# A ring of eight group buffers in place of four, input tiles and normalised rows in one memory, SiLU of the channels gathered

### Which function is being tuned?

```python
# E = 1024 channels, N = 16 states, TR = 128, K = 4 taps
proj = jnp.einsum('blh,he->bel', input_states, W_in)
hidden, gate = jnp.split(proj, 2, axis=1)
x = lax.conv_general_dilated(hidden, conv_kernel, ...)[..., :l]
hidden = jax.nn.silu(x + conv_bias[None, :, None])
ssm_p = jnp.einsum('ble,ed->bld', hs_ble, W_x)
dt, Bm, Cm = jnp.split(ssm_p, [TR, TR + N], axis=-1)
dts = jax.nn.softplus(jnp.einsum('blr,re->ble', dt, W_dt) + b_dt)
dA = jnp.exp(dts[..., None] * A[None, None])
dBu = dts[..., None] * Bm[:, :, None, :] * hs_ble[..., None]
state = a * state + bu                      # scanned over the 1024 tokens
y = jnp.einsum('ben,bn->be', state, c)
y = (scan_out + hidden * D[None, :, None]) * jax.nn.silu(gate)
return jnp.einsum('bel,eh->blh', y, W_out)
# then x1 = x + _layernorm(mixer), xf = _layernorm(x1), experts on xf, out = x1 + _layernorm(experts)
```

### What does the change do?

The ring of `h_buf` has eight buffers. The rows of `xf` lie in the memory of the input tiles `x_in`, and `bc_t` in that of `x1`; waits are added so that each use follows the last of the other. The transposed rows are copied out of PSUM in slot 8j + 17 in place of 8j + 16, and zeros are stored from `xft`. The SiLU of the eight channel blocks stands in slots 39, 39, 39, 39, 42, 46, 49, 53 in place of 19, 24, 29, 34, 39, 44, 49, 54; that of the gates stays in 39, 42, 46, 49, 53, 56, 60, 63. The slots of both that coincide share one pair of table loads.

```diff
-RING = 4
+RING = 8
@@
-SILU = [s + 7 for s in PROJECT]
+SILU = [39, 39, 39, 39, 42, 46, 49, 53]
@@ mixer
-        bc_t = sb("bc_t", [2 * N, CH])
@@
-        xf = sb("xf", [P, TT, H])
+        bc_t = x1[0:2 * N, :]
+        xf = x_in
@@ load_x(ch, j), SyncE
                 if j == 0:
                     sp.wait_ge(t_ln1, ch.tile(0))
+                    apart(sp)
+                    sp.wait_ge(s_xf_out, ch.at(16 * TT, -2 * 16 * TT))
+                    apart(sp)
+                    sp.wait_ge(t_xft, ch.at(TT, -2 * TT))
+                    apart(sp)
@@ zero_slots(u), ScalarE
-                act.dma_start(zero_rows[u], xf[:, 0, :]...
+                act.dma_start(zero_rows[u], xft[:]...
@@ ScalarE
+            def all_turned(ch):
+                return min(ch.at(TT, 3 * TT), NCHUNK * TT) if isinstance(ch.pair, int) else ch.at(TT, 3 * TT)
@@ bc_copy(ch)
                 act.wait_ge(s_bc_out, ch.at(16, 0))
+                act.wait_ge(s_x1_out, ch.at(16 * TT, -16 * TT))
+                act.wait_ge(a_c, ch.at(2 * TT, -2 * TT))
@@ finish_xf(ch, j)
                 if j == 0:
-                    act.wait_ge(s_xf_out, ch.at(16 * TT, 0))
-                    act.wait_ge(s_zero, 16 * ET)
+                    act.wait_ge(t_ln1, all_turned(ch))
@@ xft_copy(ch, j)
+                if j == 0:
+                    act.wait_ge(s_zero, 16 * ET)
@@ slot(now, ready, done)
-                            if s == 8 * j + 16:
+                            if s == 8 * j + 17:
                                 xft_copy(done, j)
```

More of the change, by code:

```diff
@@ L128, in sandwich @@
     with ExitStack() as outer:
-        keep_w = outer.enter_context(nc.sbuf_tensor("route_w", [P, NTILE, TOPK], F32))
-        keep_slot = outer.enter_context(nc.sbuf_tensor("route_slot", [P, NTILE, TOPK], I32))
         ident = outer.enter_context(nc.sbuf_tensor("ident", [P, P], F32))
@@ L133, in sandwich @@
         mixer(nc, ident, eps, x, wpack, w_x, wgate, params, w_dt, w_out, xe_d, x1_d, xf_d, xft_d, bc_d)
-        tail(nc, keep_w, keep_slot, ident, eps, sup_t, sdown_t, gate_t, bias_bc, wexp, out,
+        tail(nc, ident, eps, sup_t, sdown_t, gate_t, bias_bc, wexp, out,
              xe_d, ye_d, x1_d, xf_d, xft_d)
@@ L428, in _ @@
             step(nc.gpsimd.memset(ident[:], 0.0))
-            step(nc.gpsimd.memset(xf[:, 0, :], 0.0))
+            step(nc.gpsimd.memset(xft[:], 0.0))
             pool.wait_ge(g_setup, 2)
@@ L502, in zero_slots @@
             def zero_slots(u):
-                act.dma_start(zero_rows[u], xf[:, 0, :].unsqueeze(1).to_broadcast((P, NE * CAP // P // ET, H))
+                act.dma_start(zero_rows[u], xft[:].unsqueeze(1).to_broadcast((P, NE * CAP // P // ET, H))
                               ).then_inc(s_zero, 16)
@@ L1032, in _, with tail @@
             run_slots(dve, slot)
-def tail(nc, keep_w, keep_slot, ident, eps, sup_t, sdown_t, gate_t, bias_bc, wexp, out,
+def tail(nc, ident, eps, sup_t, sdown_t, gate_t, bias_bc, wexp, out,
          xe_d, ye_d, x1_d, xf_d, xft_d):
@@ L1043, in sem @@
             return ctx.enter_context(nc.semaphore(name))
+        keep_w = hold(ctx, "route_w", [P, NTILE, TOPK])
+        keep_slot = hold(ctx, "route_slot", [P, NTILE, TOPK], I32)
         sup = hold(ctx, "sup", [P, KH, HS])
```

### Where does the old version spend its time?

One profiled execution on the slowest core, in us unless ns is written; L12 is line 12 of the kernel. 1 busy time (PEld: TensorE's weight loads), 2 busy tenths in 40 slices (PEclk: granted clock), 3 DMA queues, 4 the chain that ended last, 5 costly groups with the idle time before them and its releaser, 6 DMA issues. The chain is left out here.

```text
span 3111.1 us, 27932 instructions
## 1 busy us (share of the span) xinstructions
PE 2734.4 (88%) x6880; PEld 1251.9 (40%) x6880; DVE 2182.3 (70%) x2766; ACT 1582.6 (51%) x2755; POOL 2169.4 (70%) x1142
## 2 busy tenths in 40 slices
PE   7578988988998898899889888988679998999998
PEld 3233333333333333333333333333235555666443
DVE  2498788888878897887899788789823332222666
ACT  3356656756765675676567567655321111221443
POOL 0499888888888888888888888899904444001774
PEclk9799999999999999999999999998889998999999
DMA  3422501131131113113111311300054231887542
GB/s 114 153 98 78 194 24 51 31 130 44 45 130 35 45 38 130 44 45 124 38 48 37 130 45 44 126 24 31 0 187 152 87 138 57 271 270 250 177 134 83
DMA packets 130505, 301.81 MB, mean 97 GB/s; under 512 B 22848, under 2 KB 23104, under 8 KB 125856
## 3 DMA queue, kind: packets, MB, share of 16 engines
q1 hardware_dynamic: 96928, 243.61, 23.6%
q0 software_dynamic: 25088, 39.59, 3.7%
q10 hardware_dynamic: 8320, 16.78, 1.4%
HBM read 243.05 MB, written 101.19 MB: 111 GB/s over the span
## 5 line engine op out<-in xcount | busy, mean ns | idle before, releaser
L449 POOL TENSOR_TENSOR h_buf<-dtu,b_bc 128x1024 f32<-128x1024 f32 x512 | 1201.1, 2357 | 192.5 <-PE y_p L803 180.5
L803 PE MATMUL y_p<-h_buf,ident 128*128 128x512 f32 x2048 | 1034.0, 638 | 188.1 <-POOL h_buf L459 187.7
L629 ACT ACTIVATE a_p<-dts,par 128x512 f32<-128x512 f32 x1024 | 664.0, 681 | 493.1 <-DVE h_buf L960 362.6
L803 PEld LDWEIGHTS y_p<-h_buf,ident 128*128 128x128 f32 x2048 | 398.5, 202 | 750.0 <-issue 435.5
L459 POOL TENSOR_TENSOR h_buf<-h_buf,c_bc 128x1024 f32<-128x1024 f32 x256 | 603.0, 2356 | 80.4 <-ACT state L611 50.5
L949 DVE TENSOR_TENSOR_SCAN a_p<-a_p,state,h_buf 128x512 f32<-128x512 f32 x256 | 314.8, 1276 | 52.3 <-ACT a_p L629 39.3
L949 DVE TENSOR_TENSOR_SCAN h_buf<-a_p,state,h_buf 128x512 f32<-128x512 f32 x256 | 312.3, 1268 | 51.9 <-POOL h_buf L449 42.4
L949 DVE TENSOR_TENSOR_SCAN a_p<-a_p,h_buf 128x512 f32<-128x512 f32 x256 | 299.7, 1216 | 59.5 <-ACT a_p L629 49.9
L949 DVE TENSOR_TENSOR_SCAN h_buf<-a_p,h_buf 128x512 f32<-128x512 f32 x256 | 296.7, 1206 | 62.8 <-POOL h_buf L449 61.7
L960 DVE TENSOR_TENSOR h_buf<-a_p,c_bc 128x1024 f32<-128x1024 f32 x256 | 311.9, 1218 | 3.3
L743 PE MATMUL hid_p<-xnt,wp 128*128 128x512 f32 x512 | 257.0, 629 | 26.2 <-DVE edge L923 17.6
(11 more groups left out here) (165 smaller groups left out, 3147.3 us busy)
## 6 DMA issues: line engine op xcount, KB each, us to landing
b_bc<-bc_scratch SPq DMA_DIRECT2D x64, 512.0 KB, 6.6
c_bc<-bc_scratch SPq DMA_DIRECT2D x64, 512.0 KB, 6.6
we<-in_wexp SPq DMA_DIRECT2D x32, 1024.0 KB, 6.9
wp<-in_wpack SPq DMA_DIRECT2D x66, 256.0 KB, 2.7
wg<-in_wgate SPq DMA_DIRECT2D x64, 256.0 KB, 2.6
xe_scratch<-xf ACTq DMA_DIRECT2D x8, 2048.0 KB, 7.6
xe<-xe_scratch SPq DMA_DIRECT2D x32, 512.0 KB, 4.0
ye_scratch<-yo POOLq DMA_DIRECT2D x32, 512.0 KB, 7.5
```

The costliest lines, as they stand in the source:

```text
L449: nc.gpsimd.tensor_tensor(h_buf[:, g % RING], dtu[:, e % 2, :].unsqueeze(1).to_broadcast((P, GN, CH)), b_bc[:, g * GN:(g + 1) * GN, :], AL ...
L629: nc.scalar.activation(bank_of(g, k), dts[:, e % 2, :], ACT.Exp, scale=a_neg[:, e, n:n + 1]).then_inc(a_exp, 1)
L803: mm = nc.tensor.matmul(y_p[:], ident[:], h_buf[:, g % RING, k, :], start=False, stop=(g == NG - 1 and k == GN - 1))
```

### How long did it take before?

| | us |
|---|---|
| median of 3 runs | 3121.24 |
| lowest and highest | 3113.48, 3125.44 |
| the profiled execution | 3112.77 |
| its span | 3111.1 |
| TensorE (PE) busy | 2734.4, 88% |
| VectorE (DVE) busy | 2182.3, 70% |
| GpSimd (POOL) busy | 2169.4, 70% |
| ScalarE (ACT) busy | 1582.6, 51% |

### What happened to the run time?

Run time went down by 1.7%.

| | before | after |
|---|---|---|
| median, us | 3120.2 | 3066.36 |
| lowest and highest | 3113.48, 3125.44 | 3063.23, 3071.98 |
| span of the profiled execution | 3111.1 | 3065.9 |
| first to last gating of y (VectorE), us | 159.4 to 2259.8 | 159.8 to 2217.1 |

The ratio is 0.9831, with a 95% interval of 0.9806 to 0.9855: 54 us or 1.7% faster. Both medians are of four runs; 3121.24 us, from which the forecast counts, was that of the first three. Of the 45.2 us between the two spans, 43.1 lie between the first and the last gating of y, so nearly all of the gain is made in the loop of the mixer.

The account below looks back on a forecast made before the run. The prediction took GpSimd, VectorE and TensorE in the mixer as nearly level, stopping each other in turn. From 3121 us it took 90 for the ring and 20 for the SiLU: 3011 us, range 2950 to 3085.

Parts of the forecast that it names:

- the ring: GpSimd's input term in the mixer: eight buffers in place of four save 90 us, half of 180.5 us of waits for TensorE.
- the gathered SiLU: ScalarE: channel and gate SiLU share slots, so 14 pairs of table loads per chunk become 8; gain 20 us.
- That eight buffers take GpSimd's wait for TensorE away: GpSimd's 180.5 us of waits for TensorE to sum the group four slots back vanish almost wholly.
- That half of it, 90 us, becomes time: Of GpSimd's 180.5 us of waits for TensorE over the whole span, half was counted as gain: 90 us.
- part of the gain would turn into waits: VectorE's and GpSimd's other waits remain and TensorE is 88% busy, so only half of 180.5 us was counted.
- the kept states: GpSimd's wait for the kept states, 46.8 us from 470 to 2020 us, which the ring doesn't touch.
- VectorE's wait for TensorE in the gating of y: A wait of 42.5 us from 470 to 2020 us, which the ring doesn't touch.
- TensorE's 88%: TensorE is 88% busy in the mixer, so part of the ring's gain turns into waits there.
- That gathering the SiLU brings 20 us: Twelve loads of 1.283 us, 15.4 us of ScalarE per chunk, go; a quarter of VectorE's exponential wait becomes 20 us.
- a quarter of VectorE's 73.0 us of waits for the exponentials: Some 13 us of waits per chunk; a quarter over seven chunks, less what four SiLUs in slot 39 return: 20 us.
- That the shared memory and the later copy cost nothing: The later copy and added waits for shared memory cost nothing visible, as what they wait for is slots back.

### Why the gain was half of the forecast

The forecast was 110 us, 90 for the ring and 20 for the gathered SiLU, of which 54 came; the direction and the engine were right, the sizes of both terms were not.

**That eight buffers take GpSimd's wait for TensorE away: right.** GpSimd's idle time before its input term went from 192.5 us, 180.5 of them for TensorE, to 12.4. This is the main cause of the measured outcome: with the SiLU put back in its old slots the kernel took 3067.2 us, the same as the whole change (3066.4), and with the ring put back to four buffers it took 3105.2 us. The Trainium skill, Perfetto Trace Analysis, Optimization Strategy, says that the same gap, repeating on the engine that should be saturated, can mean that there isn't room for the next tile, as with too few buffers. The trace agrees: the gap before the input term, 139 times, went with the larger ring.

**That half of it, 90 us, becomes time: too much.** The ring was worth 39 us on top of the rest, and some 50 us together with the later copy and the shared memory. The step that failed was to take half of one engine's idle time as the gain, a half that no row gave, without going through what that engine would wait for next. GpSimd's product with C, two slots behind the input term, needs VectorE's scan and, in every second chunk, ScalarE's copy of the last state. Freed of TensorE, GpSimd ran into those, and into VectorE's last step of the softplus (`dts`), from which the input terms of a channel block start: its waits for the scan went from 18.2 to 84.7 us, for the copy from 50.5 to 115.2, for `dts` from 13.8 to 31.0. That is 148 of the 180 us. The prediction did say that part of the gain would turn into waits, and named two: the kept states, which is one of the three, and VectorE's wait for TensorE in the gating of y, which hardly grew (42.5 to 46.9 us in a stretch of 1550 us). The two waits of GpSimd for VectorE it didn't name.

**The largest of the waits that grew is for a 0.18 us copy behind a burst of other work.** GpSimd waited for ScalarE's copy of the states for 115 us, 50 before. With that wait left out, and the copy still made but from other data, the kernel took 3040.5 us, 26 us less. With four buffers the same was worth 11 to 16 us, which the noise doesn't part from 26. So the copy held back at most a part of what was missing: most of its 115 us turned into waits for VectorE when it was left out. ScalarE is 48% busy, but its work is in order, and the copy stands behind softplus, and at times the layer norm and a convolution tap: in one case VectorE's scans were done at some 1800.1 us and the copy was made at 1804.01.

**Behind that, VectorE holds more than TensorE.** With VectorE's scans cut to 456 of the 512 tokens (its busy time 112 us less) the kernel after the change took 37 us less; with TensorE's sums of the states cut to 440 tokens (its busy time 90 us less) it took 8 us less. The prediction took TensorE's 88% as a reason why part of the gain would be lost on it; the engine with the highest share wasn't where time was to be had. The granted clock was 0.958 with the shorter scans and 0.940 with the shorter sums, for 0.951, which widens the distance between the two by an amount that wasn't measured. Where no next chunk is prepared, GpSimd itself is the limit, 200.2 us busy of 201.0, and there its 10.4 us of waits for TensorE became 10.7 us of time; in the seven chunks ahead some 170 us of such waits went and 32 us were gained. How the rest, in the chunks with the next one between, is shared among VectorE's convolutions, the clock and the order of the slots stays open; GpSimd's own work was not shortened in a run.

**That gathering the SiLU brings 20 us: not so here.** Twelve table loads of 1.283 us left each chunk that prepares a next one, and ScalarE was busy 113 us less. Beside the ring of eight that was worth nothing measurable: VectorE's wait for the exponentials fell from 69.3 to 59.7 us in a stretch of 1550 us, and its wait for the output projection rose from 9.2 to 24.6. With four buffers the SiLU and the later copy together were worth 12 us. The prediction counted a quarter of VectorE's 73.0 us of waits for the exponentials in that stretch, 18 us, as time; some 10 us of it went with the SiLU moved, and the wait for the output projection took their place.

**That the shared memory and the later copy cost nothing: not contradicted, and the copy may have helped.** With the ring of eight and both of them, but the SiLU in its old slots, the kernel is as fast as the whole. Neither was run alone. But the copy of the transposed rows had made ScalarE wait 118.0 us for TensorE from 470 to 2020 us; one slot later it waited 41.0 us, and 24.0 us with the SiLU in its old slots. The prediction put this at nothing, and a part of the 12 us may be its due.

### What carries over to other kernels?

When engines are nearly level and locked in a ring, take a wait that goes away as a bound of the gain and not as the gain; before pricing it, list what the freed engine needs next in its order, and who makes that. Here it was VectorE's scan and, in every second chunk, a tiny copy on an engine that was half idle, queued behind a burst of other work. And price each kind of chunk by itself: in the last one, where GpSimd ran full afterwards, the wait became time one for one, and in the others about a fifth of it did.

### What did the runs show of the hardware?

A pair of table loads around one SiLU cost ScalarE no more than the two loads: in the kernel before they start at 1000.10 and 1002.04 us, take 1.28 us each, and the SiLU begins at 1001.39 and the next exponential at 1003.34.

```profile
1000.10 1.28 ACT L575 ACT_TABLE_LOAD   x1
...
1001.39 0.63 ACT L575 ACTIVATE hs<-hs 128x512 f32<-128x512 f32 x1
...
1002.04 1.28 ACT L704 ACT_TABLE_LOAD   x1
...
1003.34 1.30 ACT L629 ACTIVATE a_p<-dts,par 128x512 f32<-128x512 f32 x2
```

The Trainium skill, ScalarE: Activation LUTs, What ACT_TABLE_LOAD costs, gives some 1283 ns for the load and some 1380 ns for a drain, 2.66 us for each switch. The load's own time agrees; no drain is to be seen between these instructions, and the measurement decides.

Less work on TensorE came with a lower granted clock: with the sums of the states shortened it was 0.95 in place of 0.97 from 470 to 2020 us. The group of these sums, in the kernel after the change and with them shortened:

```profile
L814 PE MATMUL y_p<-h_buf,ident 128*128 128x512 f32 x2048 | 1013.4, 628 | 150.7 <-POOL h_buf L463 146.6
```
```profile
L814 PE MATMUL y_p<-h_buf,ident 128*128 128x440 f32 x2048 | 904.3, 575 | 191.9 <-POOL h_buf L463 184.1
```

They were busy 109.1 us less, but TensorE as a whole only 90.1. The other 19 us came back on matmuls that the edit left as they were: the mean of those of the hidden projection went from 621 to 638 ns, and that of the skip term from 730 to 767. That the lower clock did this is the likely reading; nothing else was changed in the kernel, but the clock was not varied by itself.
